# A Strassen-split temporal convolution block on one core: the weight splits of GpSimd moved to VectorE, a new load order, and a new order of VectorE beside the second convolution

## What was changed

The start: all big loads go through SyncE's queue in the order of use (before, the parts of w1 went through ScalarE's). The product A12·B21 of unit 0 runs ahead of S1·T1. The sums S2, S3, S4 and the low parts of S2, S3, S4 and w2 are computed by VectorE, not GpSimd. The raw w2 is loaded into the place of its own low part, in two halves, where before it lay in the ring slot of unit 2. The second convolution of unit 0 is cut into six blocks ahead of S3·T3 and two behind it.

Every later pair: on VectorE the low part of T3's second half (`split_t(p, S3_T3, 1)`) comes ahead of `add_out(ua, 6)`, and no longer behind it and the first side tap of D11; `side(p, D11, 0)` and `add_out(ua, 7)` come behind the four `split_d(ub, m)`.

```diff
     def first_of(p):
-        return 2 + 9 * p
+        return 4 + 9 * p
...
-        return first_of(p) + at + (1 if p == 0 and at < 4 else 0)
+        return first_of(p) + at
...
         if u == 0:
-            return first_of(0) + 3
+            return first_of(0) + 2
         p = (u + 1) // 2
...
         w2_hi = sb("w2_hi", [P, MB, KB, P], f32r)
+        w2_at = nc.sbuf_base
         w2_lo = sb("w2_lo", [P, MB, KB, P], f32r)
+        w2_raw = nc.alloc_sbuf_tensor_at("w2_raw", [P, MB, KB, P], f32, offset=w2_at)
         q_hi = sb("q_hi", [P, 2, KH, COLS], f32r)
...
         CELL = KH * MH * P
-        raw2 = xs[:, 2, :, :, :].rearrange("p k t s -> p (k t s)")
         raw3 = xs[:, 3, :, :, :].rearrange("p k t s -> p (k t s)")
...
         S3, S4 = A21, A12
-        w2_raw = [raw2[:, n * CELL:(n + 1) * CELL].rearrange("p (k o) -> p k o", k=KB) for n in range(MB)]
...
         a22_loaded = sem("a22_loaded")
-        w2_loaded = [sem(f"w2_loaded{j}") for j in range(MB)]
+        w2_loaded = [sem(f"w2_loaded{h}") for h in range(2)]
         params_loaded = sem("params_loaded")
...
-        used = {0: (product_done, 2 * MH), 1: (product_done, 3 * MH), 2: (product_done, 4 * MH)}
+        used = {0: (product_done, 3 * MH), 1: (product_done, 2 * MH), 3: (product_done, 4 * MH)}
+        used[2] = used[0]
         for p in range(PAIRS):
...
             used[operand_of_d(u)] = (o_done, KB * (u + 1))
+        used[8] = used[6]
...
-            load(0, 0)
-            load(0, 1)
+            for h in range(2):
+                sp.dma_start(A11[:, half(h)], w1[:, 2 * h:2 * h + 2, 0:MH, :]).then_inc(a11_loaded[h], 16)
+                load(0, h)
+            for h in range(2):
+                sp.dma_start(A12[:, half(h)], w1[:, KH + 2 * h:KH + 2 * h + 2, 0:MH, :]).then_inc(a12_loaded[h], 16)
+                load(0, 2 + h)
+            sp.dma_start(A21, w1[:, 0:KH, MH:MB, :]).then_inc(a21_loaded, 16)
             sp.dma_start(A22, w1[:, KH:KB, MH:MB, :]).then_inc(a22_loaded, 16)
-            load(0, 2)
-            load(0, 3)
             load(1, 0)
             load(1, 1)
-            for j in range(MB):
-                sp.dma_start(w2_raw[j], w2[:, j, :, :]).then_inc(w2_loaded[j], 16)
-            load(1, 2)
-            load(1, 3)
-            sp.wait_ge(w2_lo_ready, MB)
+            for h in range(2):
+                sp.dma_start(w2_raw[:, :, KH * h:KH * h + KH, :],
+                             w2[:, :, KH * h:KH * h + KH, :]).then_inc(w2_loaded[h], 16)
+                load(1, 2 + h)
             for j in (0, 2, 1, 3):
...
                 sp.wait_ge(wc_lo_ready[i], 1)
+            sp.wait_ge(s_ready[2], 1)
             for j in range(KB // 2):
...
-            def split_sum(i, s):
-                pool.wait_ge(wc_hi_ready[i], 1)
-                nc.gpsimd.tensor_tensor(wc_lo[:, i, :, :, :], s, wc_hi[:, i, :, :, :].bitcast(f32),
-                                        ALU.subtract).then_inc(wc_lo_ready[i], 1)
-            for j in range(MB):
-                pool.wait_ge(w2_hi_ready, j + 1)
-                nc.gpsimd.tensor_tensor(w2_lo[:, j, :, :], w2_raw[j], w2_hi[:, j, :, :].bitcast(f32),
-                                        ALU.subtract).then_inc(w2_lo_ready, 1)
-            pool.wait_ge(s_ready[1], 1)
-            nc.gpsimd.tensor_tensor(S3, A11, A21, ALU.subtract).then_inc(s_ready[3], 1)
-            nc.gpsimd.tensor_tensor(S2, S1, A11, ALU.subtract).then_inc(s_ready[2], 1)
-            split_sum(S3_T3, S3)
-            split_sum(S2_T2, S2)
-            pool.wait_ge(wc_lo_ready[A12_B21], 2)
-            pool.wait_ge(s_ready[2], 1)
-            nc.gpsimd.tensor_tensor(S4, A12, S2, ALU.subtract).then_inc(s_ready[4], 1)
-            split_sum(S4_B22, S4)
...
-            def conv2(u):
+            def conv2(u, k0=0, k1=KB):
                 n = operand_of_d(u)
-                for k in range(KB):
+                for k in range(k0, k1):
                     if KB * u + k >= OB:
...
                     for j in range(MB):
-                        if u == 0 and k == 0:
-                            pe.wait_ge(w2_lo_ready, j + 1)
+                        if u == 0 and j == 0 and k % KH == 0:
+                            pe.wait_ge(w2_lo_ready, k // KH + 1)
                         if k == 0:
...
             product(A11_B11, 0, 0, w_ps, first=True)
+            product(A12_B21, 1, 1, w_ps, starts=False, first=True)
             product(S1_T1, 0, 0, z_ps, first=True)
-            product(A12_B21, 1, 1, w_ps, starts=False, first=True)
-            product(A22_T4, 2, 2, z_ps, starts=False, first=True)
+            product(A22_T4, 3, 2, z_ps, starts=False, first=True)
             for p in range(PAIRS):
...
                     of_pair(A12_B21, w_ps, first_y, 0)
-                    conv2(0)
+                    conv2(0, 0, 6)
                 else:
...
                 of_pair(S3_T3, w_ps, y11_done, MH * p, first=(p == 0))
-                if p > 0:
+                if p == 0:
+                    conv2(0, 6, KB)
+                else:
                     conv2(b(p - 1))
...
         def _(act):
-            for h in range(2):
-                act.dma_start(A11[:, half(h)], w1[:, 2 * h:2 * h + 2, 0:MH, :]).then_inc(a11_loaded[h], 16)
-            act.dma_start(A21, w1[:, 0:KH, MH:MB, :]).then_inc(a21_loaded, 16)
-            for h in range(2):
-                act.dma_start(A12[:, half(h)], w1[:, KH + 2 * h:KH + 2 * h + 2, 0:MH, :]).then_inc(a12_loaded[h], 16)
             act.dma_start(params[:, :], small).then_inc(params_loaded, 16)
...
-            def split_w2(j):
-                act.wait_ge(w2_loaded[j], 16)
-                nc.scalar.activation(w2_hi[:, j, :, :], w2_raw[j], ACT.Copy).then_inc(w2_hi_ready, 1)
+            def split_w2(h):
+                act.wait_ge(w2_loaded[h], 16)
+                ks = slice(KH * h, KH * h + KH)
+                nc.scalar.activation(w2_hi[:, :, ks, :], w2_raw[:, :, ks, :],
+                                     ACT.Copy).then_inc(w2_hi_ready, 1)
...
             split_x(0, 0, 0, 1)
-            split_sum(S1_T1, S1, 1)
             split_w(A12_B21, 0, A12, a12_loaded[0])
...
             split_x(1, 0, 1, 1)
+            split_sum(S1_T1, S1, 1)
...
                 act.wait_ge(t_ready, h + 1)
-                split_b(2, h, yd[:, T_AT[h], :, :])
-            split_w2(0)
-            split_w2(1)
+                split_b(3, h, yd[:, T_AT[h], :, :])
             act.wait_ge(params_ready, 1)
             for c in range(MH):
-                first_y_of(2, c, w_ps, Y_A, 0)
+                first_y_of(1, c, w_ps, Y_A, 0)
             for c in range(MH):
...
             split_x(operand_of(0, A11_B11), a(0), 0, 1)
-            split_w2(2)
-            split_w2(3)
+            split_w2(0)
+            split_x(operand_of(0, A12_B21), a(0), 1, 0)
+            split_x(operand_of(0, A12_B21), a(0), 1, 1)
             for c in range(MH):
...
                 center(D21, c)
+            split_w2(1)
...
-                split_x(operand_of(p, A12_B21), a(p), 1, 0)
-                split_x(operand_of(p, A12_B21), a(p), 1, 1)
                 if p > 0:
+                    split_x(operand_of(p, A12_B21), a(p), 1, 0)
+                    split_x(operand_of(p, A12_B21), a(p), 1, 1)
                     center_of(p - 1, D12, 0, y12_done)
...
-                if p == 0:
-                    split_sum(S3_T3, S3, 3)
-                    split_sum(S2_T2, S2, 2)
                 begin_y11(p, 0)
...
                 if p == 0:
+                    split_sum(S3_T3, S3, 3)
+                    split_sum(S2_T2, S2, 2)
                     split_sum(S4_B22, S4, 4)
...
+            def split_sum(i, raw):
+                dve.wait_ge(wc_hi_ready[i], 1)
+                nc.vector.tensor_tensor(wc_lo[:, i, :, :, :], raw, wc_hi[:, i, :, :, :].bitcast(f32),
+                                        ALU.subtract).then_inc(wc_lo_ready[i], 1)
+            def split_w2(h):
+                dve.wait_ge(w2_hi_ready, h + 1)
+                ks = slice(KH * h, KH * h + KH)
+                nc.vector.tensor_tensor(w2_lo[:, :, ks, :], w2_raw[:, :, ks, :], w2_hi[:, :, ks, :].bitcast(f32),
+                                        ALU.subtract).then_inc(w2_lo_ready, 1)
...
             split_b(0, 0, 1, x_half(0, 0, 1))
-            dve.wait_ge(a21_loaded, 16)
-            dve.wait_ge(a22_loaded, 16)
-            nc.vector.tensor_tensor(S1, A21, A22, ALU.add).then_inc(s_ready[1], 1)
-            dve.wait_ge(wc_hi_ready[S1_T1], 1)
-            nc.vector.tensor_tensor(wc_lo[:, S1_T1, :, :, :], S1, wc_hi[:, S1_T1, :, :, :].bitcast(f32),
-                                    ALU.subtract).then_inc(wc_lo_ready[S1_T1], 1)
             split_w(A12_B21, 0, A12)
...
             split_b(1, 1, 1, x_half(0, 1, 1))
+            dve.wait_ge(a21_loaded, 16)
+            dve.wait_ge(a22_loaded, 16)
+            nc.vector.tensor_tensor(S1, A21, A22, ALU.add).then_inc(s_ready[1], 1)
             for h in range(2):
...
```

(84 more changed lines are left out.)

## The computation

```python
y = einsum('nchw,oc->nohw', x, w1) + b1
z = y as rows (clip, h, w), 512 channels, 8 frames
o = dw(z, wb1, bb1) + dw(z, wb2, bb2) + dw(z, wb3, bb3) + dw(z, wb4, bb4)   # depthwise over frames, 1, 3, 5 and 7 taps
out = x + einsum('nihw,oi->nohw', o back as frames, w2) + b2
```

## The kernel as it stood

| | |
|---|---|
| time, median of 3 | 2080.91 us (2079.89 to 2081.13) |
| the profiled execution: time, span | 2080.37 us, 2078.2 us |
| TensorE busy | 2020.4 us, 97%, 8832 matmuls |
| VectorE busy | 1769.3 us, 85% |
| ScalarE busy | 735.8 us, 35% |
| GpSimd busy | 28.5 us, 1% |
| mean granted TensorE clock | 0.996 |

### Profiler output for the unedited kernel

One profiled execution on the slowest core, in us unless ns is written; L12 is line 12 of the kernel. 1 busy time (PEld: TensorE's weight loads), 2 busy tenths in 40 slices (PEclk: granted clock), 3 DMA queues, 4 the chain that ended last, 5 costly groups with the idle time before them and its releaser, 6 DMA issues.

```text
span 2078.2 us, 23447 instructions
## 1 busy us (share of the span) xinstructions
PE 2020.4 (97%) x8832; PEld 1661.4 (80%) x8832; DVE 1769.3 (85%) x2499; ACT 735.8 (35%) x944; POOL 28.5 (1%) x20
## 2 busy tenths in 40 slices
PE   6899999999999999999999999999999999999998
PEld 4688888888888888888888888888888888888886
DVE  6897987988979879889798798897887988978986
ACT  4244243332442433424424334244243342442430
POOL 3100000000000000000000000000000000000000
PEclk9999999999999999999999999999999999999999
DMA  9389979679596794988969998979969679597674
GB/s 197 54 114 123 90 93 103 115 89 114 89 114 114 73 126 88 99 123 66 131 94 93 133 55 118 104 98 119 93 94 98 124 85 112 91 115 115 72 58 82
DMA packets 1067937, 211.33 MB, mean 102 GB/s; under 512 B 1065264, under 2 KB 1067312, under 8 KB 1067824
## 3 DMA queue, kind: packets, MB, share of 16 engines
q1 hardware_dynamic: 1066064, 208.21, 87.9%
q10 hardware_dynamic: 1760, 1.62, 0.3%
HBM read 107.00 MB, written 102.76 MB: 101 GB/s over the span
## 4 chain that ended last, share of the span: by engine, by line
PE 58%; DVE 38%; issue 2%; ACT 1%; DMA 0%; DVEq 0%; SPq 0%; ACTq 0%
DVE yd L606 20%; PE o_ps L316 9%; PE o_ps L317 9%; PE o_ps L318 9%; PE w_ps L299 6%; PE w_ps L301 6%; PE w_ps L300 6%; DVE xs L618 5%; DVE q_lo L546 4%; PE z_ps L299 4%; PE z_ps L300 4%; PE z_ps L301 4%; DVE q_lo L612 3%; DVE yd L573 3%; DVE yd L579 2%
## 5 line engine op out<-in xcount | busy, mean ns | idle before, releaser
L606 DVE SCALAR_TENSOR_TENSOR yd<-yd,params 128x448 f32<-128x448 f32 (+2 forms) x1176 | 657.4, 616 | 3.4 <-ACT yd L418 3.4
L316 PE MATMUL o_ps<-q_hi,w_hi 128*128 128x512 f32 x1568 | 610.1, 389 | 3.1 <-DVE q_lo L612 3.1
L317 PE MATMUL o_ps<-q_lo,w_hi 128*128 128x512 f32 x1568 | 610.0, 389 | 0.0
L318 PE MATMUL o_ps<-q_hi,w_lo 128*128 128x512 f32 x1568 | 610.0, 389 | 0.0
L618 DVE SCALAR_TENSOR_TENSOR xs<-o_ps,params,xs 128x512 f32<-128x512 f32 x392 | 292.9, 747 | 168.3 <-PE o_ps L318 168.3
L372 ACT ACTIVATE q_hi<-yd 128x1024 fp32r<-128x1024 f32 x194 | 202.8, 1057 | 635.3 <-DVE yd L573 372.1
L299 PE MATMUL w_ps<-q_hi,wc_hi 128*128 128x512 f32 x784 | 310.2, 396 | 40.8 <-DVE q_lo L546 40.8
L316 PEld LDWEIGHTS o_ps<-q_hi,w_hi 128*128 128x128 f32 x1568 | 294.3, 188 | 65.0 <-issue 2.0
L317 PEld LDWEIGHTS o_ps<-q_lo,w_hi 128*128 128x128 f32 x1568 | 294.3, 188 | 61.1
L318 PEld LDWEIGHTS o_ps<-q_hi,w_lo 128*128 128x128 f32 x1568 | 294.3, 188 | 61.1
L301 PE MATMUL w_ps<-q_hi,wc_lo 128*128 128x512 f32 x784 | 307.1, 392 | 0.0
(11 more groups left out here) (38 smaller groups left out, 1109.8 us busy)
## 6 DMA issues: line engine op xcount, KB each, us to landing
xs<-x_dram SPq DMA_DIRECT2D x272, 256.0 KB, 5.3
out_dram<-xs SPq DMA_DIRECT2D x272, 256.0 KB, 5.7
xs<-x_dram SPq DMA_DIRECT2D x16, 240.0 KB, 4.0
out_dram<-xs SPq DMA_DIRECT2D x16, 240.0 KB, 8.0
xs<-x_dram SPq DMA_DIRECT2D x16, 224.0 KB, 3.8
out_dram<-xs SPq DMA_DIRECT2D x16, 224.0 KB, 7.6
xs<-x_dram SPq DMA_DIRECT2D x16, 208.0 KB, 3.9
out_dram<-xs SPq DMA_DIRECT2D x16, 208.0 KB, 8.3
```

What stands on the lines that cost most here:

```text
L316: nc.tensor.matmul(o, hi, q_hi[:, n % 2, j, :], start=(j == 0), stop=False)
L317: nc.tensor.matmul(o, hi, q_lo[:, n % 2, j, :], start=False, stop=False)
L318: last = nc.tensor.matmul(o, lo, q_hi[:, n % 2, j, :], start=False, stop=(j == MB - 1))
L606: nc.vector.scalar_tensor_tensor(d, yd[:, Y_OF[q], c, of], taps[:, m, tap:tap + 1], d, ALU.mult, ALU.add).then_inc(sides_done[q], 1)
```

## Timing with the edit

Run time went down by 2.2%.

| | before | after |
|---|---|---|
| time, median of 4 | 2080.62 us (2079.89 to 2081.13) | 2034.38 us (2033.59 to 2035.07) |
| ratio, 95% interval | | 0.9778 (0.9761 to 0.9795) |
| span of the profiled execution | 2078.2 us | 2032.9 us |
| TensorE busy | 2020.4 us | 2008.6 us |
| GpSimd busy | 28.5 us | 1.9 us |

The account below looks back on a forecast made before the run. TensorE was taken to bound the kernel, busy 97% of the span, the rest mostly waits for VectorE's low parts. 23 us from the pairs plus 15.6 us from the start made 38.6 us: 2043 us, range 2033 to 2058.

Parts of the forecast that it names:

- a wait that comes once per pair: Every pair: TensorE waits for the low part of T3's second half; moving it about 2 us forward should save 23 us.
- a start held up by GpSimd's work and late loads: Kernel start: VectorE slowed beside GpSimd, TensorE idle and low clock, later loads; the change should gain 15.6 us there.
- the price of a wait: Per-pair wait at T3's second half: 1.06 us each, 24.4 us together, of which 23 us should go.
- 6.2 and 2.9 us of waits that go: Near the start: TensorE's idle times of 6.17 us and 2.89 us, both counted as gone.
- 3.5 us of low clock behind the first: Product from 43.94 to 52.90 us: 8.96 us instead of 5.5, 3.5 us charged to low clock after idling.
- 2 us of earlier loads: Kernel start: earlier loads were counted as a gain of 2 us.
- 6 us for two later waits with the clock behind them: Start: two later waits of 1.3 and 3.0 us and the clock after them, counted as a 6 us gain.
- 5 us of new waits at unit 0's taps and at S3: Beside the second convolution: work moved to VectorE delays first low parts of unit 0's taps and S3, costing 5 us.
- The danger named: VectorE, at unit b's tap low parts before its D11 taps, delays each pair some 3 us: about 2114 us; slower 0.04.

## Afterwards

### Why the prediction was right

- **The forecast.** The sum of the forecast was 38.6 us, which gave 2043 us in a range of 2033 to 2058 us; 2034.38 us was measured, 46.2 us faster. The direction and the two causes (a wait that comes once per pair, and a start held up by GpSimd's work and late loads) were right. The size was short by 7.6 us, nearly all of it in the steady part, and the measured time lies near the lower end of the range.

- **The main cause: one low part per pair, late behind two operations that nobody was waiting for yet.** S3·T3 is one of the seven products of a pair. Of the 46.0 us that TensorE gained up to the last unit, 30.0 us come from this product in 23 pairs. In each, TensorE stood behind the sixth matmul of S3·T3 until VectorE had the low part of T3's second half, and VectorE did an output addition and a side tap first. With that low part put ahead of them in the old kernel, and its sum ahead of one more addition, and nothing else changed, the time fell from 2081.61 to 2051.93 us, and the time from one pair to the next fell from 82.96 to 81.66 us, as it is with the whole change (81.65 us). What is left is TensorE's own work: two convolutions of 21.76 us and seven products of 5.44 us make 81.60 us.

- **The step that was mis-sized: the price of a wait.** The prediction took 1.06 us a pair, as the list of waits has it, and called it 23 us in all. S3·T3 of the second pair took 6.79 us before and 5.49 us after, 1.30 us a pair and 30 us in all. TensorE's rows of that product, first in the kernel before (its first row, the three rows at the wait, and the first row behind the product), then in the kernel after (its first row and the first row behind it):

```profile
150.81 0.39 PE L299 MATMUL w_ps<-q_hi,wc_hi 128*128 128x512 f32 x1
...
151.94 0.39 PE L301 MATMUL w_ps<-q_hi,wc_lo 128*128 128x512 f32 x1
153.38 0.50 PE L299 MATMUL w_ps<-q_hi,wc_hi 128*128 128x512 f32 x1 [1.06 <-DVE q_lo L546]
153.72 0.39 PE L300 MATMUL w_ps<-q_lo,wc_hi 128*128 128x512 f32 x1
...
157.60 0.39 PE L316 MATMUL o_ps<-q_hi,w_hi 128*128 128x512 f32 x1
...
134.78 0.39 PE L284 MATMUL w_ps<-q_hi,wc_hi 128*128 128x512 f32 x1
...
140.27 0.39 PE L301 MATMUL o_ps<-q_hi,w_hi 128*128 128x512 f32 x1
```

The list counts the idle time from the modelled end of the last matmul (0.39 us after its start), but matmuls start every 0.227 us, so TensorE is late 0.16 us before the list begins to count, and the first matmul after the wait is followed 0.34 us later, 0.11 us more than usual. 1.06 + 0.16 + 0.11 = 1.33 us, which is the measured price within 0.03 us; the price of a short wait is read from start to start.

- **The start: the sum came out right by luck, its terms did not.** The prediction added 6.2 and 2.9 us of waits that go, 3.5 us of low clock behind the first, 2 us of earlier loads and 6 us for two later waits with the clock behind them, less 5 us of new waits at unit 0's taps and at S3: 15.6 us. 16.0 us came (S1·T1 of the first pair starts at 91.26 instead of 107.28 us). No wait stands at unit 0's taps or at S3. The new ones are 1.38 us for the low part of S1's sum, 2.73 us for a bank that ScalarE reads only after it has rounded the next operand, and 2.42 us at A22·T4, behind which the clock fell once more (0.50 of full speed, the 1.2 GHz level, from 84.2 to 87.0 us). Counted from start to start of the products, they cost about 8.9 us with that fall, not 5. What made up for it is that more went away: about 14.5 instead of 12.6 us at the two waits, with 1.7 us of low clock behind the second one that had no term, and about 4.2 instead of 2 us through the earlier loads. The two later waits gave 6.2 us.

- **GpSimd held VectorE up: right.** With the eight operations put back on GpSimd, and 12 us of work off VectorE's list, the kernel took 2047.06 us, 12.7 us more. One operation of a side tap, of about 0.5 us, took 4.95 us: it began with GpSimd's operation (33.55 and 33.54 us) and ended 0.42 us after it (38.50 and 38.08 us). The group of six that holds it took 4.3 us longer beside that one operation of 4.54 us, so in this place GpSimd cost VectorE about its own length once, and not a share of its speed. The Trainium skill, "SBUF — State Buffer", section "Who interferes with whom", states that a VectorE instruction with two inputs in SBUF contends with a GpSimd instruction that reads SBUF, and its section "Summary: rules for kernel authors" that the second one to issue then blocks fully until the first finishes. By that rule the tap should end a tap's length behind GpSimd's operation; the trace agrees, with 0.42 us behind it in one place and 0.49 us in the other.

- **The loads: right, and worth more than said.** With w1 in ScalarE's queue again, the first matmul came at 10.20 instead of 8.87 us and a wait of 2.36 us stood in the first product; the time was 2039.68 us, 4 to 5 us more, and in the profiled execution about 1.5 us of it is a fall of the clock behind a later wait. The prediction had 2 us for the loads and no term for the clock: its first rise, seen in the first matmul that is followed after 0.24 us instead of 0.43 us, came at 12.47 us in the new kernel and at 19.44 us in the old one.

- **The cut of unit 0's second convolution: not seen.** The prediction gave it no term of its own. In one piece the kernel took 2042.41 us, 8.0 us more. The operands of S3 and S2 share a slot, so the second cannot be split before S3·T3 is done; the two blocks that were put in between (5.44 us) cover the splitting. Without them TensorE waited 2.51 us at S2·T2, where it had not waited, and then 4.38 instead of 2.42 us at A22·T4. Of the 6.0 us lost up to S1·T1, 1.4 us were a fall of the clock ahead of these waits.

- **Undoing the parts of the start does not add up.** GpSimd 12.5, the cut 6.0 and the loads 4.7 us, read at S1·T1 of the first pair, make 23.2 us against a gain of 16.0 us. All three hold a fall of the clock of about 1.6 us behind the 2.73 us wait, which the profiled execution of the whole change does not have, and each was undone in a kernel that is tight in the other places. Such a place in a single trace is also no more exact than some 2 us: the old kernel and the one with only the low part moved have the same start, and S1·T1 came at 107.28 us in one and at 109.37 us in the other, where the clock stayed low for 13 matmuls instead of 6 behind the same wait of 3.0 us. What the earlier place of A12·B21 and the new place of the raw w2 give by themselves was not tried.

- **The danger named did not come.** The forecast of a slower kernel rested on VectorE standing at the low parts of unit b's taps. In the kernel after they are done in 2.49 us from 1034.89 us, and TensorE wants the first at about 1038.6 us, when S3·T3 ends.

### What to carry to other kernels

A wait that comes once per loop is read first: 1.3 us in each of 23 pairs was worth nearly twice all the work on the start, and it went when one low part was moved ahead of two operations that nobody was waiting for yet. Before work is given to an idle engine, the trace shows whether the busy engine's rows get longer beside it; and where two operands in a row share a buffer, other work belongs between their uses.

### What the runs showed of the hardware that was not expected

- With GpSimd's eight operations put back, a VectorE operation beside one of GpSimd's did not run slower but stood until the other was done: 4.95 us for one operation of a side tap, whose five neighbours shared the other 2.4 us of their group of six. It goes the other way too, as far as GpSimd's rows tell: its second low part of w2 began at 41.53 us, while VectorE was at a low part until about 42.6 us, and took 5.55 us instead of the 4.54 us of the first.
- The length of an idle time did not tell by itself whether the granted clock falls. It fell to the 1.2 GHz level behind 2.06 us (with w1 in ScalarE's queue, at 88.79 us: 0.56 of full speed from 88.7 to 92.0 us) and behind 2.42 us (the kernel after, at 84.21 us), and not behind 2.51 us (the convolution in one piece, at 80.28 us: the matmuls went on every 0.23 us). Behind the same wait of 2.73 us it fell in the three kernels in which one part of the start was undone and not in the profiled execution of the kernel after. The fall cost about 1.6 us: A11·B11 of the first pair took 7.17 us from start to start of the next product in the kernel with the convolution in one piece, and 5.57 us in the kernel after.
